# A graph network in three passes: the first pass's sums and edge products over high and low parts

## What was changed

The edge products of the first pass and the sums of its messages go over high and low parts in the short float format. The transposed edge rows and W1 get a high part (a copy) and a low part (a subtraction), and a product is three passes: high by high, low by high, high by low. The message windows get a high part (copied by GpSimd) and a low part (VectorE), the one-hots are written in the short format, and each tile's sum is two matmuls. The new tiles lie over tiles that the third pass uses. TensorE's transposes and products of the edges wait for VectorE's low part where they waited for ScalarE's copy. The edge means and the low parts of the other weights move from ahead of the first pass into its steps 2 and 4.

```diff
+        rowsT_hi, rowsT_lo = edgeT_hi[:, :, 0:EDGES], edgeT_hi[:, :, EDGES:2 * EDGES]
+        onehot_r = edgeT_lo[:, :, :].rearrange("p k (u q) -> p k u q", u=U)
+        window_hi, window_lo = [t[:, :, :].rearrange("p k (u f) -> p k u f", u=U) for t in (aggT_hi, aggT_lo)]
...
             def transposes(self, pe, g):
-                        pe.wait_ge(self.s_xT, g.back(1).done(1))
+                        pe.wait_ge(self.s_xT if self.w_hi is None else self.s_xL, g.back(1).done(1))
...
             def products(self, pe, g):
-                    pe.wait_ge(self.s_xT, g.done(1))
+                    pe.wait_ge(self.s_xT if self.w_hi is None else self.s_xL, g.done(1))
...
+                        both = bank[1 + g.slot(2)][:, v * 2 * D:(v + 1) * 2 * D]
+                        if self.w_hi is None:
+                            mm = pe.matmul(both, rowsT[:, g.slot(2), v * P:(v + 1) * P],
+                                           self.w[:, :, :].rearrange("p k o -> p (k o)"), start=True, stop=True)
+                        else:
+                            mm = split_product(pe, both, [(rowsT_hi[:, g.slot(2), v * P:(v + 1) * P], rowsT_lo[:, g.slot(2), v * P:(v + 1) * P],
+                                                           self.w_hi[:, :, :].rearrange("p k o -> p (k o)"),
+                                                           self.w_lo[:, :, :].rearrange("p k o -> p (k o)"))])
...
+            def low_T(self, dve, g):
+                if g.real():
+                    if g.follows(2):
+                        dve.wait_ge(self.s_mm, g.back(2).done(1))
+                    dve.wait_ge(self.s_xT, g.done(1))
+                    dve.tensor_tensor(rowsT_lo[:, g.slot(2), :], bank[0][:, 0:EDGES], rowsT_hi[:, g.slot(2), :],
+                                      ALU.subtract).then_inc(self.s_xL, 1)
...
             def gpsimd(pool, edges, nodes):
+                        if n.follows(2):
+                            pool.wait_ge(s_ag, n.back(2).done(1))
...
-                        pool.tensor_copy(inv_all[:, bass.ds(n.number * U, U)], window1[:, n.slot(4), :, INV]).then_inc(s_dr, 1)
+                        pool.tensor_copy(inv_all[:, bass.ds(n.number * U, U)], window1[:, n.slot(4), :, INV])
+                        pool.tensor_copy(window_hi[:, n.slot(2), :, :], window1[:, n.slot(4), :, 0:D]).then_inc(s_dr, 1)
...
             def tensor(pe, edges, nodes):
                         for t in range(U):
-                            mm = pe.matmul(spread(sums, t), window1[:, n1.slot(4), t, 0:D], onehot[:, n1.slot(2), t, :],
+                            pe.matmul(spread(sums, t), window_hi[:, n1.slot(2), t, :], onehot_r[:, n1.slot(2), t, :], start=False, stop=False)
+                            mm = pe.matmul(spread(sums, t), window_lo[:, n1.slot(2), t, :], onehot_r[:, n1.slot(2), t, :],
                                            start=False, stop=(t == U - 1))
...
             def vector(dve, edges, nodes):
                 if edges:
-                    edge_means(dve)
-                    weights_low(dve)
+                    edge_inverses(dve)
                 def step(g, n):
+                    if edges and g.static and g.number == 2:
+                        edge_means(dve)
+                    if edges and g.static and g.number == 4:
+                        weights_low(dve)
...
                     e.mixed(dve, g.back(2), u_mean if joined else u_all)
+                    e.low_T(dve, g)
                     if n.real():
                         dve.wait_ge(s_dr, n.done(1))
-                        make_onehot(dve, n, node_iota_u, s_oh, s_ag)
+                        make_onehot(dve, n, node_iota_u, s_ag, onehot_r)
+                        dve.tensor_tensor(window_lo[:, n.slot(2), :, :], window1[:, n.slot(4), :, 0:D], window_hi[:, n.slot(2), :, :],
+                                          ALU.subtract).then_inc(s_oh, 1)
```

More of the change, by code:

```diff
@@ L195, in build @@
         w2b = sb("w2b", [P, 2, D])
+        w1_hi, w1_lo = sb("w1_hi", [P, 2, D], F32R), sb("w1_lo", [P, 2, D], F32R)
         r1_hi, r1_lo = sb("r1_hi", [P, D], F32R), sb("r1_lo", [P, D], F32R)
@@ L260, in build, with __init__ @@
         class ConvEdges:
-            def __init__(self, name, table, w, out_rows, buffer):
+            def __init__(self, name, table, w, out_rows, buffer, w_hi=None, w_lo=None):
                 self.table, self.w, self.out_rows, self.buffer = table, w, out_rows, buffer
+                self.w_hi, self.w_lo = w_hi, w_lo
+                self.s_xL = sem(name + "_rowsT_low_ready") if w_hi is not None else None
                 self.s_idx = sem(name + "_sources_ready")
@@ L293, in products @@
                     for v in range(V):
-                        mm = pe.matmul(bank[1 + g.slot(2)][:, v * 2 * D:(v + 1) * 2 * D], rowsT[:, g.slot(2), v * P:(v + 1) * P],
-                                       self.w[:, :, :].rearrange("p k o -> p (k o)"), start=True, stop=True)
+                        both = bank[1 + g.slot(2)][:, v * 2 * D:(v + 1) * 2 * D]
[6 more added lines that the diff above has]
+                                                           self.w_lo[:, :, :].rearrange("p k o -> p (k o)"))])
                     mm.then_inc(self.s_mm, 1)
@@ L302, in copy_T @@
                     act.wait_ge(self.s_T, g.done(1))
-                    act.activation(rowsT[:, g.slot(2), :], bank[0][:, 0:EDGES], ACT.Copy).then_inc(self.s_xT, 1)
+                    act.activation((rowsT if self.w_hi is None else rowsT_hi)[:, g.slot(2), :], bank[0][:, 0:EDGES],
+                                   ACT.Copy).then_inc(self.s_xT, 1)
+            def low_T(self, dve, g):
[5 more added lines that the diff above has]
+                                      ALU.subtract).then_inc(self.s_xL, 1)
             def first_part(self, act, g, weights):
@@ L425, in store_nodes, with make_onehot @@
                 sp.dma_start(view(table, at), buffer[:, n.slot(4), :, :]).then_inc(s_put[n.slot(4)], 16)
-        def make_onehot(dve, n, iota, s_oh, s_ag):
+        def make_onehot(dve, n, iota, s_ag, out):
             if n.follows(2):
                 dve.wait_ge(s_ag, n.back(2).done(1))
-            dve.tensor_tensor(onehot[:, n.slot(2), :, :], iota[:, :].unsqueeze(1).to_broadcast([P, U, P]),
-                              rel_all[:, bass.ds(n.number * U, U)].unsqueeze(2).to_broadcast([P, U, P]), ALU.is_equal).then_inc(s_oh, 1)
+            return dve.tensor_tensor(out[:, n.slot(2), :, :], iota[:, :].unsqueeze(1).to_broadcast([P, U, P]),
+                              rel_all[:, bass.ds(n.number * U, U)].unsqueeze(2).to_broadcast([P, U, P]), ALU.is_equal)
         def make_weighted_onehot(dve, n, iota, s_oh, s_ag):
@@ L584, in first_phase @@
         def first_phase():
-            e = ConvEdges("conv1", x, w1, messages[0], mess1)
+            e = ConvEdges("conv1", x, w1, messages[0], mess1, w1_hi, w1_lo)
             s_x = sems("nodes1_x_loaded", 4)
@@ L800, in step @@
                     if n.real():
-                        make_onehot(dve, n, node_iota, s_oh, s_ag)
+                        make_onehot(dve, n, node_iota, s_ag, onehot).then_inc(s_oh, 1)
                     n1 = n.back(1)
@@ L1111, in _ @@
                 act.wait_ge(s_w, 16 * WEIGHTS)
+                act.activation(w1_hi[:, :, :], w1[:, :, :], ACT.Copy)
                 act.activation(r1_hi[:, :], r1[:, :], ACT.Copy)
@@ L1249, in _, with edge_inverses @@
                                          op0=ALU.mult, op1=ALU.add)
-        def edge_means(dve):
+        def edge_inverses(dve):
             dve.tensor_tensor_scan(run_b[:, ::-1], same[:, ::-1], ones_row[:, :], 1.0, ALU.mult, ALU.add).then_inc(s_st, 1)
@@ L1258, in edge_means @@
             dve.reciprocal(edge_inv[:, :], edge_count[:, :]).then_inc(s_op, 1)
+            dve.wait_ge(s_whi, 1)
+            dve.tensor_tensor(w1_lo[:, :, :], w1[:, :, :], w1_hi[:, :, :], ALU.subtract)
+        def edge_means(dve):
             dve.wait_ge(s_pr, ENDS_T)
@@ L1276, in weights_low @@
         def weights_low(dve):
-            dve.wait_ge(s_whi, 1)
             dve.tensor_tensor(r1_lo[:, :], r1[:, :], r1_hi[:, :], ALU.subtract)
```

## What the kernel has to compute

```python
def spline_conv(x, src, dst, u, W, root, bias):
    h = jnp.einsum('nd,kdo->kno', x, W)                      # W: (2, 128, 128)
    msg = (1.0 - u)[:, None] * h[0][src] + u[:, None] * h[1][src]
    agg = jax.ops.segment_sum(msg, dst, num_segments=n)
    cnt = jax.ops.segment_sum(jnp.ones_like(u), dst, num_segments=n)
    agg = agg / jnp.maximum(cnt, 1.0)[:, None]
    return agg + x @ root + bias

x = _layernorm(x + spline_conv(spline_conv(x, ..., W1, root1, b1), ..., W2, root2, b2))
h = relu(concat(x[row], edge_attr) @ W1a + b1a) @ W1b + b1b  # per edge, then mean by destination
x = _layernorm(x + relu(concat(x, agg, u) @ W2a + b2a) @ W2b + b2b)
```

## The kernel as it stood

| | |
|---|---|
| time, median of 3 runs (lowest to highest) | 1766.22 us (1762.21 to 1767.32) |
| the profiled execution: its own time, its span | 1761.33 us, 1759.4 us |
| TensorE (PE) busy, span | 1624.8 us, 92% |
| VectorE (DVE), ScalarE (ACT), GpSimd (POOL) busy | 61%, 59%, 47% |
| mean DMA rate over the span; in the first pass from 320 to 480 us | 199 GB/s; 294 GB/s at a busy share of 0.94 |
| first pass, node transposes (L636) of two steps that follow each other start at | 304.66 and 309.10 us |
| one-hots (L431), VectorE, 128x512 float32, both inputs in SBUF | 680 ns |
| addition in the third pass (L882), GpSimd, 128x512 float32 | 1291 ns |
| copy of the transposed edge rows (L303), ScalarE, 128x256 float32 | 381 ns |

### Profiler output for the unedited kernel

The page is one execution under the profiler, slowest core; times in us unless marked ns, Lnnn a source line. Parts: engine busy times, 40 slices in busy tenths (PEclk is TensorE's granted clock), DMA queues, the critical chain, the costliest instruction groups (busy, mean ns, idle before and its releaser), DMA issues. The chain is left out here.

```text
span 1759.4 us, 44579 instructions
## 1 busy us (share of the span) xinstructions
PE 1624.8 (92%) x11183; PEld 1453.1 (83%) x11210; DVE 1078.7 (61%) x3783; ACT 1032.2 (59%) x2555; POOL 829.6 (47%) x1197
## 2 busy tenths in 40 slices
PE   2799999999959889889779999999999999999997
PEld 1699999999946666667579999999999999999986
DVE  3555555555527777777635666666666666666665
ACT  0456556556536767767635666666666666666655
POOL 4565656655258766664073333344444443333211
PEclk9899999999989999999989999999999999999999
DMA  2599999999959999999854444444444444444431
GB/s 73 150 301 300 297 299 297 299 295 292 290 163 269 306 282 307 297 292 291 235 152 131 136 136 136 140 137 137 136 139 137 134 139 136 134 134 134 127 119 61
DMA packets 422667, 350.59 MB, mean 199 GB/s; under 512 B 46544, under 2 KB 350354, under 8 KB 422578
## 3 DMA queue, kind: packets, MB, share of 16 engines
q1 hardware_dynamic: 268738, 206.70, 38.6%
q10 hardware_dynamic: 135024, 104.30, 18.7%
q0 software_dynamic: 18816, 38.57, 7.9%
HBM read 207.83 MB, written 141.56 MB: 199 GB/s over the span
## 5 line engine op out<-in xcount | busy, mean ns | idle before, releaser
L882 POOL TENSOR_TENSOR node_in<-node_in,b2b_bc 128x512 f32<-128x512 f32 x98 | 126.5, 1291 | 467.4 <-PE banks L913 467.4
L347 POOL DMA_INDIRECT erows<-in_x_dram,src_now x196 | 206.4, 1053 | 80.9 <-issue 50.0
L347 POOL DMA_INDIRECT erows<-x_tab,src_now x196 | 204.5, 1043 | 72.7 <-issue 45.4
L480 ACT ACTIVATE std<-mv,eps 128x4 f32<-128x4 f32 x196 | 58.1, 297 | 292.6 <-DVE mv L471 219.7
L347 POOL DMA_INDIRECT erows<-y_tab,src_now x196 | 200.2, 1022 | 47.0 <-issue 44.8
L311 ACT ACTIVATE part<-banks,omu_mean 128x128 f32<-128x128 f32 x392 | 122.8, 364 | 164.9 <-PE banks L294 155.0
L294 PE MATMUL banks<-w,rowsT 128*128 128x256 f32 x784 | 209.0, 390 | 3.6 <-DVE mess L323 3.6
L712 DVE TENSOR_TENSOR done<-banks,node_in 128x512 f32<-128x512 f32 x98 | 67.8, 692 | 187.2 <-PE banks L666 181.3
L500 ACT ACTIVATE done<-val,nmr,rstd 128x128 f32<-128x128 f32 x392 | 161.0, 491 | 0.0
L1032 DVE TENSOR_TENSOR aggT_lo<-banks,aggT_hi 128x512 fp32r<-128x512 f32 x98 | 67.8, 692 | 149.2 <-ACT aggT_hi L992 149.2
L323 DVE SCALAR_TENSOR_TENSOR mess<-banks,u_mean,part 128x128 f32<-128x128 f32 x392 | 118.8, 345 | 56.7 <-ACT part L311 55.4
(11 more groups left out here) (173 smaller groups left out, 4471.4 us busy)
## 6 DMA issues: line engine op xcount, KB each, us to landing
window<-messages SPq DMA_DIRECT2D x784, 64.0 KB
window<-messages SPq DMA_DIRECT2D x392, 65.0 KB
node_in<-in_x_dram SPq DMA_DIRECT2D x98, 256.0 KB
x_tab<-val ACTq DMA_DIRECT2D x98, 256.0 KB, 2.7
z_tab<-done ACTq DMA_DIRECT2D x98, 256.0 KB
node_in<-z_tab ACTq DMA_DIRECT2D x98, 256.0 KB
y_tab<-done ACTq DMA_DIRECT2D x98, 256.0 KB
node_in<-y_tab SPq DMA_DIRECT2D x98, 256.0 KB, 2.7
```

The lines of the kernel that those rows point to most:

```text
L347: pool.indirect_dma_start(erows[:, g.slot(8), v, :], None, table, IndirectOffsetOnAxis(ap=src_now[:, g.slot(8), v:v + 1], axis=0), bounds_ ...
L882: pool.tensor_tensor(node_in[:, n.slot(8), :, :], node_in[:, n.slot(8), :, :], b2b_bc[:, :].unsqueeze(1).to_broadcast([P, U, D]), ALU.add) ...
```

## On the chip

Run time went down by 0.72%.

| | before | after |
|---|---|---|
| median (lowest to highest), 4 runs each | 1766.77 us (1762.21 to 1768.55) | 1751.14 us (1747.66 to 1751.59) |
| profiled execution: time, span | 1761.33, 1759.4 us | 1747.66, 1745.5 us |
| PE, DVE, ACT, POOL busy | 92, 61, 59, 47% | 92, 68, 59, 51% |
| first pass: first to last store of x1 | 85.3 to 498.9 us | 86.4 to 488.7 us |
| median step of the first pass | 4.44 us | 4.29 us |

The ratio of the times is 0.9928, with a 95% interval of 0.9899 to 0.9958.

A forecast was written before the change was run, and what follows sets the result against it. TensorE's order was taken as the limit, the DMA engines just behind: products gain 16 us, the DMA engines allow 13, less 4 for late steps is 9 us, giving 1757 us, range 1736 to 1785 us.

The forecast's parts named there:

- The path: First pass: TensorE's order limits the 4.44 us step, DMA engines just behind; shorter edge products gain, the sums don't.
- The sums gain nothing: First-pass message sums: eight passes of 128 columns stay near 0.11 us each in the short format, so no gain.
- The products gain 0.16 us a step, in 98 steps: First-pass edge products: four passes of 0.87 us become six of 0.71 us, 16 us in all.
- The DMA engines allow 0.13 us: First pass: at 0.97 busy share a 4.44 us step can fall only to 4.31 us, 13 us in all.
- The added work costs 4 us: First pass: 1.06 us of VectorE work leaves 0.6 of 1.66 us slack; 4 us given back for steps with late windows.
- the late windows: First pass: a late-landing window, with GpSimd's copy after it, leaves less than 0.6 us slack; 4 us for such steps.
- The way to the other side: First-pass sums: eight passes take 0.21 us each, 0.8 us a step more, 1829 us; slower by over 0.3% had 0.30.

## Review

### Why the prediction was right, and where its terms were off

The kernel was forecast at 1757 us, 9 us faster, and took 1751.14 us; the ratio of 0.9928 is 13 us of 1767, with 7 to 18 us in its interval. The path was right. The room of the DMA engines was misread, and the number of steps that gain and the cost of the added work were mis-sized.

**The main cause.** The order of TensorE's work sets the step of the first pass, and the edge products in the short format shorten it. With the products alone changed the median step was 4.29 us, that of the whole change; with the sums alone changed it was 4.44 us, that of the kernel before. From first to last store the first pass fell from 413.6 to 402.3 us, and to 400.7 us with the products alone. TensorE was busy in 199.61 of 200 us after the change. Of the profiled execution's 13.9 us, 10.2 had been won when the second pass began; 3.7 came in the second pass, which the change doesn't touch and which took 375 to 390 us in eight executions of kernels with the same second pass. These 3.7 us are not credited to the change.

**The sums gain nothing: right, and now shown.** The prediction took a pass of 128 columns in the short format to cost the 0.11 us that it costs in full float32, since each pass has its own weight load. The trace shows 0.11 us, and the step of the kernel with the sums alone changed did not move. Passes of 256 columns in the same place took 0.12 us. So between 128 and 256 the columns hardly set the price. That it is the weight load was argued, not shown; every pass in these kernels has one. The Trainium skill, "TensorE: Matmul & The Clock Gate", section "LDWEIGHTS (loading the stationary operand)", puts a load at its columns divided by 1.2, in ns, which gives an estimate of 107 ns for 128 columns; the trace's distance of 0.11 us agrees.

**The products gain 0.16 us a step, in 98 steps: right but for the count.** The step fell by 0.15 us; sums and products together went from 1.75 to 1.60 us. Between the first and the last store some 84 steps are of full length, and the steps at the end, mostly of 3.4 us, have no edge products to shorten. 84 x 0.15 us is 12.6 us; less 1.6 us for late steps (below) that is 11.0 us, beside the 11.3 us measured.

**The DMA engines allow 0.13 us: the step that missed.** It took a busy share of 0.97 as 3% of room. After the change the share was 0.97 again, with 307 GB/s instead of 298: the share didn't move while the rate did, so it doesn't measure room. With one pass less in each product the plain step was 4.06 us, far under the 4.31 us that the share was taken to allow. But late steps held the mean at 4.32 us there, and at 4.34 us with the sums put back to full float32. So it is luck that the term did no harm: the 13 us it allowed lie near the 12.6 us that the steps gave. The second limit is only in part explained. SyncE issues every fourth group's window 1.4 to 3.3 us behind its load of nodes, where nearly all others follow at 0.24 to 0.38 us, and nine of the 17 late steps of the last kernel named lie behind such a window. No run took that delay away.

**The added work costs 4 us: mis-sized.** VectorE got 0.42 and 0.69 us a step (0.38 and 0.68 forecast) and GpSimd 0.60 us. They came out of waits: the slack went from 1.66 to 0.45 us, against the forecast of 0.6. The three late steps of the first pass (5.08, 4.72 and 4.71 us, against 4.29) are worth 1.6 us together, and the first store came 1.1 us later. (A step of 4.57 us where the edges end is there with the products alone changed too.) The cause of the late steps was not the late windows that the prediction named: in each, ScalarE had been held by the issue of a store for 1.22 to 1.46 us, where 0.4 us is usual, and its late copy pushed VectorE back. Such a store of 1.60 us made no step late with the products alone changed, where VectorE and GpSimd have no work for the sums. Without VectorE's subtraction for the windows the kernel took 1755.97 us, no less than with it.

**The way to the other side** had the sums' passes of 128 columns take 0.21 us each and the kernel 1829 us. The passes took 0.11 us.

### What to carry to other kernels

Price a pass of TensorE by the distance of starts in the timeline at its own number of columns: splitting into short-format passes pays where the columns fill the pass (here 256: three at 0.12 us against two at 0.22 us), and nothing at 128 columns, where a pass costs 0.11 us in either format. So of a change with several parts try each alone: here the sums' part brought nothing and put 0.69 us a step on VectorE. Slack that such work uses up is missed when another engine is late: with 0.45 us left, a store issue of 1.4 us on ScalarE made TensorE wait. When the engine that sets the order gets shorter, look at the mean step beside the median step: late arrivals show in the mean first. Look then at when the late transfer was issued before blaming the rate.

### What the runs showed of the hardware

- A pass of the short format with its own weight load took 0.11 us with 128 columns, 0.12 us with 256 and 0.23 us with 512 (the root product, 305.08 to 305.31 in the timeline after).
- The busy share of the DMA engines stayed at 0.97 to 0.98 while the rate went from 298 to 307 GB/s; it stood near its highest value well before the rate did.
- GpSimd's copy of 128x512 float32 into the short format took 601 ns, where its addition of the same size in the third pass takes 1291 ns.
- Taking 0.23 us of TensorE's work from a step of 4.29 us didn't lower the mean step at all: it went from 4.30 to 4.32 us, with 12 late steps of 74 in place of 2 of 75.
- Issuing the same store from ScalarE's queue took 0.4 us in most steps and, between 120 and 440 us, 1.40 and 1.46 us in two (147.81 and 161.08 in the timeline after); ScalarE computed nothing meanwhile.
- SyncE issued the windows 0.24 to 0.38 us behind its load of nodes in nearly all groups, and 1.4 to 3.3 us behind it in every fourth, in all eight kernels.
